# Layer 0: half of a fourth tile per octet by row fetches of SyncE, half as columns of h by ScalarE

## The diff under test

Chunk 2 of each filled octet of layer 0 loses its eighth tile from GpSimd's gathers. Rows 0 to 63 of that tile are fetched by SyncE with one DMA per row from `h_table` into a new tile `sync_rows`, 16 rows in each of the octet's first four load steps. Columns 64 to 127 are copied by ScalarE from the transposed h during the octet before, in steps 5 to 7, and turned by TensorE. VectorE mixes the two halves with operations of their own. Layer 1 keeps its plan.

```diff
-COLUMN_TILES = ({4: ("act0",), 6: ("act1", "dve0")}, {4: ("act0",), 7: ("act1", "dve0")})
+COLUMN_TILES = ({2: ("half",), 4: ("act0",), 6: ("act1", "dve0")}, {4: ("act0",), 7: ("act1", "dve0")})
 ACT_FILLS = ({0: (("act0", 0, 48),), 1: (("act0", 48, 96),), 2: (("act0", 96, 128), ("act1", 0, 16)),
-              3: (("act1", 16, 64),), 4: (("act1", 64, 128),)},
+              3: (("act1", 16, 64),), 4: (("act1", 64, 128),), 5: (("half", 64, 80),),
+              6: (("half", 80, 112),), 7: (("half", 112, 128),)},
              {0: (("act0", 0, 48),), 1: (("act0", 48, 96),), 2: (("act0", 96, 128),),
...
-NUMBERS_LOADED_AT = ({0: ("act0",), 1: ("act1", "dve0")}, {0: ("act0",), 2: ("act1",), 3: ("dve0",)})
+NUMBERS_LOADED_AT = ({0: ("act0",), 1: ("act1", "dve0"), 4: ("half",)}, {0: ("act0",), 2: ("act1",), 3: ("dve0",)})
 PLAIN_OCTETS = ((1, 2), ())
 FIRST_FILLED = (3, 1)
 TURN_STEPS = 5
 TURNS = NODE_TILES // BT
-COLUMN_NAMES = ("act0", "act1", "dve0")
+COLUMN_NAMES = ("act0", "act1", "dve0", "half")
+HALF = P // 2
+HALF_LAYERS = (0,)
+SYNC_STEPS = ((0, 1, 2, 3), (2, 3, 4, 5))
...
+        sync_rows = sb("sync_rows", [HALF, HID])
...
+        def fills_so_far(layer, name, q, p):
+
+            if ahead(layer, name):
+                return q * (OCTETS - FIRST_FILLED[layer] + 1) + (p - (FIRST_FILLED[layer] - 2))
+            return octet_count(layer, q, p)
+
+        def ahead(layer, name):
+
+            return layer == 0 and name == "half"
...
-                sp.wait_ge(columns_ready[layer][name], octet_count(layer, q, p))
+                sp.wait_ge(columns_ready[layer][name], fills_so_far(layer, name, q, p))
                 sp.sem_inc(waited["sp"], 1)
-                sp.dma_start(numbers[name][:, :], ids[bass.ds((OCTET * p + chunk) * P, P), tile:tile + 1
+                first = (OCTET * (p + 1 if ahead(layer, name) else p) + chunk) * P
+                sp.dma_start(numbers[name][:, :], ids[bass.ds(first, P), tile:tile + 1
                                                       ].rearrange("p k -> k p"), allow_slow_non_contiguous=True
                              ).then_inc(numbers_loaded[layer][name], 16)
+
+            def fetch_rows(layer, q, p, n):
+
+                sp.wait_ge(numbers_loaded[layer]["half"], 16 * (fills_so_far(layer, "half", q, p) - (1 if ahead(layer, "half") else 0)))
+                sp.sem_inc(waited["sp"], 1)
+                lo = n * LOT
+                _, nodes_of = nc.values_load_multi_w_load_instructions(
+                    numbers["half"][0:1, lo:lo + LOT], engines=(mybir.EngineType.SP,), min_val=0, max_val=N_NODES - 1,
+                    skip_runtime_bounds_check_because="node numbers")
+                table = a_table if layer else h_table
+                for e, node in enumerate(nodes_of):
+                    sp.dma_start(sync_rows[lo + e:lo + e + 1, :], table[bass.ds(node, 1), :]
+                                 ).then_inc(sync_rows_landed[layer], 16)
...
-                        if layer or not isinstance(p, int):
-                            for name in NUMBERS_LOADED_AT[layer].get(s, ()):
+                        filled = layer == 1 or not isinstance(p, int)
+                        for name in NUMBERS_LOADED_AT[layer].get(s, ()):
+                            if filled or (ahead(layer, name) and p == FIRST_FILLED[0] - 1):
                                 load_numbers(layer, q, p, name)
+                        if filled and layer in HALF_LAYERS and s in SYNC_STEPS[layer]:
+                            fetch_rows(layer, q, p, SYNC_STEPS[layer].index(s))
...
+                    if layer:
+                        sp.wait_ge(a_stored, done(32 * BLOCKS))
+                    else:
+                        sp.wait_ge(h_stored, H_STORES)
...
+            nc.gpsimd.memset(columns["half"][:, 0:HALF], 0.0).then_inc(consts_ready, 1)
...
-                if first == 0:
-                    act.wait_ge(numbers_loaded[layer][name], 16 * octet_count(layer, q, p))
+                if first == (HALF if name == "half" else 0):
+                    act.wait_ge(numbers_loaded[layer][name], 16 * fills_so_far(layer, name, q, p))
...
-                        if not isinstance(p, int):
-                            for fill in ACT_FILLS[0].get(s, ()):
+                        for fill in ACT_FILLS[0].get(s, ()):
+                            if not isinstance(p, int) or (ahead(0, fill[0]) and p == FIRST_FILLED[0] - 1):
                                 fill_columns(0, q, p, *fill)
...
-                if n < k and layer == 0:
-                    nc.vector.tensor_copy(gath[:, r, n:k, :], ps_col[:, 0:k - n, :]).then_inc(placed_columns, 1)
+                names = column_tiles(layer, i, r)
+                if names and layer == 0:
+                    chunks = sorted(COLUMN_TILES[0])
+                    octet = i[0]
+                    at = i[1] * RING + r
+                    lo = HALF if names == ("half",) else 0
+                    nc.vector.tensor_copy(gath[lo:P, r, n:k, :], ps_col[lo:P, 0:k - n, :]).then_inc(placed_columns, 1)
                 last = nc.vector.tensor_tensor(gv, gv, ps_pre[0:rows, 0:n, :], ALU.add if layer else ALU.mult)
-                if n < k and layer:
-                    last = nc.vector.tensor_copy(gath[:, r, n:k, :], ps_pre[:, n:k, :])
-                elif n < k:
-                    chunks = sorted(COLUMN_TILES[0])
-                    dve.wait_ge(placed_columns, len(chunks) * octet_count(0, q, i[0])
-                                - (len(chunks) - 1 - chunks.index(i[1] * RING + r)))
+                if names == ("half",):
+                    dve.wait_ge(sync_rows_landed[layer], 16 * HALF * octet_count(layer, q, i[0]))
+                    last = nc.vector.tensor_tensor(gath[0:HALF, r, n, :], sync_rows[:, :], ps_pre[0:HALF, n, :],
+                                                   ALU.add if layer else ALU.mult)
+                if names and layer:
+                    lo = HALF if names == ("half",) else 0
+                    last = nc.vector.tensor_copy(gath[lo:P, r, n:k, :], ps_pre[lo:P, n:k, :])
+                elif names:
+                    placed = len(chunks) * octet_count(0, q, octet) - (len(chunks) - 1 - chunks.index(at))
+                    dve.wait_ge(placed_columns, placed)
                     dve.sem_inc(waited["dve"], 1)
-                    col = gath[:, r, n:k, :]
-                    last = nc.vector.tensor_tensor(col, col, ps_pre[:, n:k, :], ALU.mult)
+                    col = gath[lo:P, r, n:k, :]
+                    last = nc.vector.tensor_tensor(col, col, ps_pre[lo:P, n:k, :], ALU.mult)
                 last.then_inc(mixed[layer], 1)
...
-                    pe.wait_ge(columns_ready[layer][name], done(octet_count(layer, q, i[0])))
+                    if ahead(layer, name):
+                        pe.wait_ge(columns_ready[layer][name], fills_so_far(layer, name, q, i[0]))
+                    else:
+                        pe.wait_ge(columns_ready[layer][name], done(octet_count(layer, q, i[0])))
```

More of the change, by code:

```diff
@@ L291, in gnn_kernel @@
         xh_in = sem("xh_in")
+        sync_rows_landed = sems("sync_rows_landed", 2)
         numbers_loaded = [{name: sem(f"numbers_loaded{l}_{name}") for name in COLUMN_NAMES} for l in range(2)]
@@ L998, in place_iota @@
                 dve.wait_ge(iota_placed, layer + 1)
-            dve.wait_ge(consts_ready, 5)
+            dve.wait_ge(consts_ready, 6)
             place_iota(0)
@@ L1097, in fill_columns @@
                 by_node = h2_t if layer else h_t
-                if first == 0:
-                    dve.wait_ge(numbers_loaded[layer][name], 16 * octet_count(layer, q, p))
+                if first == (HALF if name == "half" else 0):
+                    dve.wait_ge(numbers_loaded[layer][name], 16 * fills_so_far(layer, name, q, p))
                     dve.sem_inc(waited["dve"], 1)
@@ L1268, in _ @@
         def _(pe):
-            pe.wait_ge(consts_ready, 5)
+            pe.wait_ge(consts_ready, 6)
             pe.wait_ge(ident_ready, 2)
```

## The computation

```python
h = relu(layernorm(x))
msg = h[src] * (edge_attr_6 @ W_rbf.T)                 # layer 0, per edge
x = x + silu(segment_sum(msg, dst) @ W1.T + b1) @ W2.T + b2
h = relu(layernorm(x))
msg = silu(concat(h[src], h[dst], edge_attr_16) @ W1 + b1) @ W2 + b2    # layer 1
agg = segment_sum(msg, dst)
x = x + silu(concat(h, agg) @ W3 + b3) @ W4 + b4 + h
```

## Baseline

| | before |
|---|---|
| median of three runs | 3838.15 us |
| the profiled execution, its own time | 3845.77 us |
| its span in the profile | 3844.0 us |
| busy: GpSimd, TensorE (matmul) | 2833.5 us (74%), 2842.7 us (74%) |
| busy: VectorE, ScalarE | 1965.8 us (51%), 1900.2 us (49%) |
| gathers from `h_table`, from `a_table` | 1437 at 946 ns, 1495 at 944 ns |

### One profiled run, no edit

The page is one execution under the profiler, slowest core; times in us unless marked ns, Lnnn a source line. Parts: engine busy times, 40 slices in busy tenths (PEclk is TensorE's granted clock), DMA queues, the critical chain, the costliest instruction groups (busy, mean ns, idle before and its releaser), DMA issues.

```text
span 3844.0 us, 94060 instructions
## 1 busy us (share of the span) xinstructions
PE 2842.7 (74%) x18180; PEld 2538.4 (66%) x18180; DVE 1965.8 (51%) x8392; ACT 1900.2 (49%) x12716; POOL 2833.5 (74%) x3011
## 2 busy tenths in 40 slices
PE   2877777777777767777757777777777777777777
PEld 2776666666666767676756666666666666666666
DVE  6435555555555555555524455445544554455444
ACT  6324443454444444444325556555655565556554
POOL 7577777777777777777657777777777777777775
PEclk9665666666656665665678888888888888888888
DMA  7122222222322232223222222222223222222222
GB/s 206 41 70 76 68 68 73 74 68 68 76 71 68 68 76 71 68 68 76 72 60 68 76 75 73 73 75 75 73 73 76 75 73 73 76 75 73 73 75 63
DMA packets 290704, 286.02 MB, mean 74 GB/s; under 512 B 137115, under 2 KB 235429, under 8 KB 288825
## 3 DMA queue, kind: packets, MB, share of 16 engines
q0 software_dynamic: 95872, 196.34, 20.1%
q1 hardware_dynamic: 179503, 65.68, 7.2%
q10 hardware_dynamic: 14765, 19.20, 1.8%
HBM read 248.89 MB, written 32.06 MB: 73 GB/s over the span
## 4 chain that ended last, share of the span: by engine, by line
POOL 33%; PE 24%; issue 23%; ACT 10%; DVE 6%; ACTq 2%; DVEq 1%; DMA 1%; POOLq 0%; SPq 0%
POOL gath L621 33%; PE psum L1337 13%; ACT columns_act L768 6%; PE psum L1314 5%; PE psum L1342 3%; DVE onehot L1065 3%; ACT gath L867 2%; PE psum L1286 2%; ACTq L764 1%; ACT node_rows_buf L696 1%; PE psum L1310 1%; DVE columns_dve L1106 1%; DVE rel L1059 1%; DVE gath L1083 1%; DMA node_rows_buf<-in_x 0%
## 5 line engine op out<-in xcount | busy, mean ns | idle before, releaser
L621 POOL DMA_INDIRECT gath<-a_table,idst x1495 | 1410.6, 944 | 496.9 <-issue 448.3
L621 POOL DMA_INDIRECT gath<-h_table,idst x1437 | 1359.8, 946 | 465.6 <-issue 436.8
L1337 PE MATMUL psum<-onehot,gath 128*128 128x112 f32 x6192 | 1178.3, 369 | 528.7 <-DVE gath L1083 414.1
L1337 PEld LDWEIGHTS psum<-onehot,gath 128*128 128x128 f32 x6192 | 1104.2, 276 | 573.5 <-DVE gath L1083 389.8
L1083 DVE TENSOR_TENSOR gath<-gath,psum 128x1024 f32<-128x1024 f32 (+2 forms) x388 | 454.7, 1172 | 1050.1 <-PE psum L1314 513.0
L768 ACT COPY columns_act<-early_rows 128x1 f32 x5376 | 537.5, 187 | 334.0 <-issue 333.8
L768 ACT COPY columns_act<-node_rows_buf 128x1 f32 x5888 | 587.3, 187 | 225.3 <-issue 223.3
L1310 PE MATMUL psum<-w_rbf_s,feats 6*128 6x128 f32 x3064 | 460.3, 359 | 9.2 <-ACT columns_act L768 6.6
L1106 DVE COPY columns_dve<-node_rows_buf 128x1 f32 x2944 | 347.0, 154 | 211.0 <-issue 211.0
L1065 DVE TENSOR_TENSOR onehot<-rel,psum 128x896 f32<-128x896 f32 x392 | 425.3, 1085 | 35.9 <-issue 18.2
L1310 PEld LDWEIGHTS psum<-w_rbf_s,feats 6*128 6x128 f32 x3064 | 414.1, 254 | 41.8 <-issue 34.5
(11 more groups left out here) (151 smaller groups left out, 2018.1 us busy)
## 6 DMA issues: line engine op xcount, KB each, us to landing
gath<-a_table,idst POOLq DMA_INDIRECT x1495
gath<-h_table,idst POOLq DMA_INDIRECT x1437
early_rows<-in_ef SPq DMA_DIRECT2D x195, 64.0 KB
win_b<-b_table SPq DMA_DIRECT2D x196, 56.0 KB
feats<-in_rbf SPq DMA_DIRECT2D x382, 12.0 KB
idst<-in_ids SPq DMA_DIRECT2D x382, 8.0 KB
node_rows_buf<-in_x ACTq DMA_DIRECT2D x5, 1120.0 KB
h_table<-node_rows_buf ACTq DMA_DIRECT2D x5, 1120.0 KB
```

Of the source, the lines that this page charges most:

```text
L621: pool.indirect_dma_start(out=gath[0:rows, r, t, :], out_offset=None, in_=table, in_offset=bass.IndirectOffsetOnAxis(ap=idst[0:rows, r, t: ...
L1337: last = nc.tensor.matmul(ps_sum, messages[:, t, :], onehot[0:rows, r % 2, t, :], start=(t == 0), stop=(t == k - 1))
```

## On the chip

The edit hardly moved the run time (+0.32%).

| | before | after |
|---|---|---|
| median | 3837.31 us (10 runs) | 3848.72 us (10 runs) |
| ratio, 95% interval | 1 | 1.0032 (1.0020 to 1.0044) |
| span of the profiled execution | 3844.0 us | 3853.8 us |
| filled octets of layer 0: first mix of octet 3, first mix of the last group | 282.54, 1886.84 us | 279.43, 1895.25 us |
| so one octet (21 of them) | 76.40 us | 76.94 us |

The kernel became slower by about 12 us, where 24 us less were forecast. The octets of layer 0 hold it: 21 x 0.54 = 11.5 us more, against 9.8 us more in the span. Layer 1 is nearly the same. TensorE's granted clock doesn't tell the kernels apart: over the filled octets it was 0.61 before and 0.60 after.

What follows compares the result with a forecast made beforehand. GpSimd's gathers were taken to bound layer 0's filled octets. From 3837.31 us, 26.3 us saved by 21 gathers fewer, less 2 us put on for losses, gave an expected 3814 us, range 3807 to 3838 us.

Steps and rivals of the forecast that it cites:

- GpSimd sets the pace, a gather costs 1.251 us, 21 of them are 26.3 us.: Layer 0's filled octets: GpSimd limits, 61 gathers take 76.3 us; one gather fewer in each of 21 octets saves 26.3 us.
- The loop waits 6.1 us an octet for gathers, so 1.5 us of added work leaves about 3 us.: Loop of products, mix and sums: gather waits of 6.1 us an octet absorb the added work and GpSimd's 1.25 us speedup.
- One more transpose and three small VectorE operations, 1.5 us an octet.: Loop of products, mix and sums: TensorE's extra transpose and VectorE's three operations add an estimated 1.5 us an octet.
- ScalarE's copies fit, with no deadline near.: ScalarE: 64 more copies an octet, 10.3 us, fit into 23.7 us of waits for sums, being one octet ahead.
- SyncE falls some us behind, and the ring of four chunks has more room than that.: SyncE's load steps: 16 fetches take about 9.5 us, near one chunk's 9.5 us; the four-chunk ring absorbs the lag.
- the path named as the likeliest to a slower kernel: SyncE: at 1 us a fetch, ids come over 20 us late, GpSimd stalls perhaps 10 us an octet; about 4020 us.

## Afterwards

### Why the prediction was wrong

The main cause: GpSimd set the pace by only about 1 us an octet (eight chunks of edges; the change touches 21 octets). Right behind it stands the loop of TensorE's products, VectorE's mix (the products multiplied into the gathered rows) and TensorE's sums, with a floor of about 75.4 us an octet, and the change lengthened that loop by the mix of its new half tiles. With chunk 2 mixed in one operation again, and all fetches and copies kept, the kernel took 0.9966 of the time before; as built it took 1.0032. That step is 0.66%, about 25 us, and it eats the whole gain. Some 14 us of it (21 x 0.68) can be followed in the trace as VectorE's added work; the rest can't.

Point by point:

- "GpSimd sets the pace, a gather costs 1.251 us, 21 of them are 26.3 us." This held. 61 x 1.251 = 76.3 us stands against a measured octet of 76.40 us, and with one gather per octet dropped and nothing put in its place the kernel took 3813.94 us beside 3833.2 us before (ratio 0.9947), an octet of 75.33 us.
- "The loop waits 6.1 us an octet for gathers, so 1.5 us of added work leaves about 3 us." This is the step that failed. The 6.1 us were VectorE's whole idle time before every mix that a gather released last. In half of that time (47.9 of 96.4 us between 600 and 1800 us) TensorE's products, which the same mix needs, weren't done either, and of the other half most was no room too. With one gather per octet dropped, 91 us of those waits went in this stretch, and 75 us of waits for TensorE appeared. With a second gather dropped, so that GpSimd needed only 73.8 us, the octet stayed at 75.46 us. The room was 76.40 - 75.4 = 1.0 us, a sixth of what was read.
- "One more transpose and three small VectorE operations, 1.5 us an octet." No row stood behind this estimate. The total came out near it: the octet is 76.94 us with this mix and 75.45 us with the mix in one operation, 1.49 us. From a floor of 75.4 us that gives 76.9 us, above the 76.40 us of before. But the match is in part luck. What the added operations can be seen to cost is 0.68 us, the time by which the sums of chunk 2 start later after the mix begins (1.96 us against 1.28 us, in every octet); VectorE goes into that mix without a pause from its column copies, so nothing hides it. The transpose can't be told from nothing (0.14 us). The other half of the 1.49 us lies in later chunks, where both kernels run the same instructions, and its cause stays open.
- "ScalarE's copies fit, with no deadline near." Half right. With chunk 2 mixed in one operation the copies and fetches together cost hardly anything (an octet of 75.45 us, against 75.33 us with the gather dropped and nothing added). With the longer mix, leaving the copies out took the octet from 76.94 to 76.08 us and the ratio from 1.0032 to 1.0014. TensorE's waits for late sums explain about 0.3 us of that 0.86 us; the rest is open, and by the times the effect isn't certain.
- "SyncE falls some us behind, and the ring of four chunks has more room than that." No run speaks against this, and the path named as the likeliest to a slower kernel wasn't taken. A fetch took 0.40 us of issue, not 1 us. Without any fetch the kernel wasn't faster (ratio 1.0058), and GpSimd waited 33.1 us for node numbers between 600 and 1800 us instead of 19.8 us. There those numbers came late because SyncE had to wait for the sums that free a ring slot (879.1 us in the same stretch).

### What to carry to other kernels

Idle time that ended with a DMA isn't all room. The part that passes before the other inputs of the waiting instruction are ready has to come off first, and even what is left can be too much: of 6.1 us an octet here, 3.1 us were left after that, and the loop gave back 1.0 us. The cheap test is to drop the limiting work without putting anything in its place, and then to drop more of it; where the time stops falling is the next limit, and the difference is all that the replacement may cost. Work taken off one engine should not come back as extra operations on the loop that stands next in line. The run with the mix in one operation shows what these operations cost here, not how to do without them: its eighth tile was never put in place, and a kernel that lands both halves where one operation can mix them wasn't tried.

### What the runs showed of the hardware

SyncE issued DMAs of a single 512-byte row, addressed by a register, at 0.40 us each (16 in 6.41 us), and 1,344 of them in one execution left the gathers at 945 ns each, where they had been 946 ns.
